# Four written-out tables that order some 680 steps on four engines, replaced by other orders of the same steps

## The chip, the cores and the metric

The kernel runs on one NeuronCore of a Trainium2 chip. The metric is the device time of one execution in microseconds (us). TensorE (PE) has two levels of clock, 1.2 and 2.4 GHz, and the profile shows which share of full speed was granted. Beside it work VectorE (DVE), ScalarE (ACT), GpSimd (POOL) and SyncE (SP), which issues nearly all DMAs. Each engine runs its own list of instructions strictly in order, and waits at semaphores for the others.

## The reference

One layer of a vision tower over 32 images: 36 patches and a class token each (T = 37 tokens), C = 192 channels. Cut to what matters:

```
h = patches @ W                        # 36 tokens of 192, plus cls_tok
h = h + attn(layernorm(h))
h = h + moe(layernorm(h))

attn(x):  hn = ln(x); k, v = hn @ Wk.T, hn @ Wv.T; sr = sigmoid(hn @ Wr.T)
          y = bi_wkv(decay / T, first / T, k, v)   # two scans over the tokens, one each way, with a running maximum
          x = x + sr * y @ Wo.T
          hn = ln(x); x = x + sigmoid(hn @ Wr_f.T) * (relu(hn @ Wk_f.T)**2 @ Wv_f.T)
moe(x):   4 of 16 experts per token, out of the best 2 of 4 groups
          out = sum_e c[e] * ((silu(x @ gWg[e]) * (x @ gWu[e])) @ gWd[e]) + shared expert of width 192
```

## The kernel before

The images are cut into four groups of 6, 10, 10 and 6 images (222, 370, 370 and 222 tokens), numbered 0 to 3. Each group goes through the same tracks, written as Python generators that stop (`yield`) after each named step:

- **W**, the weights: 16 pieces are loaded into a ring of four buffers (`raw`, which lies in the tile `gates`, so its DMAs read `gates<-in_w_...`). ACT rounds a piece (`hi_...`, L367) and DVE subtracts (`lo_...`, L534 in `dve_low_parts`). A buffer is loaded again only when DVE has done the piece that was in it. The pieces are `cls mask k v r rf up0 up1 router sgu egu0` to `egu5`.
- **F**, the front: `tok` (patch embedding on PE, copied by ACT at L399), `var1`, `ln1` (normalized by ACT at L375), `tr1` (transposed by PE, written as `stack` and `full` by ACT at L387, low part by DVE at L598), `k v r`, then on DVE the two scans of the maximum `scan0 scan1` (L620), `e1 sb top sub`, the exponentials on ACT (`exps` L436 and `weights`), `sa` (L642), four scans `ab`, `weigh own sum sum2 den`, `recip` (L668, two instructions) and `z` (L672 to L676). PE then does `o` and DVE `x1` (L682).
- **M**, the middle: `var2 ln2 tr2 rf`, six pairs `up`/`mix` (PE L841 into PQ, ACT relu and square, PE L861 into PF), `h1` (L712), `var3 ln3 tr3`, `logits` (PE L851, L854, DVE L724), `scores groups rank chosen routed` (DVE L728 to L769, ends in `c_pad`).
- **C** and the expert gates: PE `cT` (L983) transposes the coefficients, ACT copies them (L511), SP writes them to DRAM (L296) and reads them back 24 times across partitions (L305). SP's order is fixed in its block: `patches(3)`, `gates_across(1)`, `store(0)`, `gates_across(2)`, `store(1)`, and so on.
- **G, Y, S**, the experts' first half, 14 units: PE gate `g` and value `v`, ACT silu `e` (L500), DVE product `s` (L789). `v` of a unit waits for `e` of the unit before it, `g` for `s` of two before it. **X**: DVE multiplies by the gates (`x`, L798). **D**: PE's second half `d` (L861 into PA). `X:end` (L804) adds to `h1`, then `store`.

In `dve_mid`, `h1` of group g waits until the output of group g-2 is stored, since they share a buffer:

```
            if g >= 2:
                v.wait_ge(out_stored[g - 2], 16 * GROUP[g - 2].tiles)
```

And on PE `tok` of group 2 waits for the last part of M0's `tr3`, as both use PF. The order in which each engine takes the steps of all tracks is written out in the tables `PE_ORDER`, `ACT_ORDER`, `DVE_ORDER` and `POOL_ORDER`; `advance` runs each generator on to the named step. A step that has several stops of one name (four `ab`, three `sub`, two `weigh`) is run to its next stop of that name, and what is left of it goes along with the track's next entry. `F1:o` below means step `o` of group 1.

Of the kernel before, what the change touches and what calls it, by code (L numbers as in the profile page):

```python
# [79 lines left out]
def build(nc, A):  # L80
    ctx = ExitStack()
    with ctx:
# [265 lines left out]
        def _(pool):  # L348
# [6 lines left out]
            def root(n, g, cols):  # L355
                G = GROUP[g]
                pool.wait_ge(var_ready[n], at(var_ready[n], g, 1))
                nc.gpsimd.tensor_tensor(small[n]["rstd"][0:G.tp, 0:cols, 0:G.tiles], small[n]["var"][0:G.tp, 0:cols, 0:G.tiles],  # L358
                                        minus_half[0:G.tp, 0:cols, 0:G.tiles], ALU.pow).then_inc(pool_rstd[n], 1)

            for n, g in POOL_ORDER:
                root(n, g, 2 if n == 1 else 1)
# [647 lines left out]
def _order(*parts):  # L1010

    return [tuple(e.split(":")) for part in parts for e in part.split()]


POOL_ORDER = [(1, 0), (1, 1), (2, 0), (3, 0), (2, 1), (1, 2), (3, 1), (1, 3), (2, 2), (3, 2), (2, 3), (3, 3)]
PE_ORDER = _order(
# [15 lines left out]
)  # L1032
ACT_ORDER = _order(
# [10 lines left out]
)  # L1044
DVE_ORDER = _order(
# [16 lines left out]
)  # L1062


# [73 lines left out]
```

## Time and profile before

| | |
|---|---|
| time, median of 3 runs | 291.76 us (290.15 to 292.57) |
| the profiled execution's own time | 292.57 us |
| its span | 290.7 us |
| PE busy | 236.9 us (82%) |
| DVE busy | 204.8 us (70%) |
| ACT busy | 143.5 us (49%) |
| POOL busy | 15.5 us (5%) |

The span is the profile's stretch from first to last instruction; 1.9 us of the time lie around it. The mean granted clock of the span was 0.91.

### The profile page before, as it was taken

The numbers are of one execution on the slowest core, as the hardware profiler recorded it, in microseconds if no ns is written. First come the engines' busy times: TensorE is split into PE (matmuls) and PEld (weight loads), VectorE is DVE, ScalarE is ACT, GpSimd is POOL, SyncE is SP. The second block draws the span as 40 slices with busy tenths as digits, with TensorE's granted clock in tenths as the row PEclk, the third lists the DMA queues.
The fourth block names the chain that finished last, engine by engine and source line by source line (L and its number), as shares of the span: only waits on it lengthen the run. The fifth ranks groups of instructions, "written<-read, shape, count | busy, mean of one in ns | idle before, by whom it ended". The sixth has DMA issues, their size and how long they took to land.

```text
span 290.7 us, 4373 instructions
## 1 busy us (share of the span) xinstructions
PE 236.9 (82%) x1460; PEld 223.0 (77%) x1460; DVE 204.8 (70%) x501; ACT 143.5 (49%) x298; POOL 15.5 (5%) x25
## 2 busy tenths in 40 slices
PE   1393138486487999998999999999999399999994
PEld 1282137375376889988999899999999399999993
DVE  4369988999899579999995899688310546544343
ACT  2378825867216978754267885422551122212220
POOL 4101002000101100001110000100000000000000
PEclk9868557959669999999999999999999689999999
DMA  5664065300000540000002620000353000004300
GB/s 154 198 206 144 11 236 157 114 0 0 0 2 3 103 116 2 1 2 0 3 0 82 180 81 0 3 1 0 76 179 105 0 0 1 2 15 106 86 25 26
DMA packets 12985, 17.60 MB, mean 61 GB/s; under 512 B 2321, under 2 KB 10916, under 8 KB 12836
## 3 DMA queue, kind: packets, MB, share of 16 engines
q1 hardware_dynamic: 12692, 17.22, 20.6%
q8 instruction: 12, 0.20, 0.3%
q10 hardware_dynamic: 272, 0.11, 0.1%
q14 instruction: 9, 0.07, 0.1%
HBM read 16.33 MB, written 0.99 MB: 60 GB/s over the span
## 4 chain that ended last, share of the span: by engine, by line
PE 43%; DVE 32%; issue 16%; ACT 5%; DMA 2%; POOL 2%; POOLq 0%; SPq 0%; DVEq 0%; ACTq 0%
PE PA L861 10%; PE PG L841 9%; PE PF L861 8%; PE PG L843 6%; DVE S L647 4%; DVE mx L620 3%; DVE S L652 2%; DVE stats L570 2%; DMA w_tok<-in_w_tok 2%; ACT norm L375 2%; PE PG L861 2%; DVE K L668 2%; DVE mx L637 2%; POOL rstd L358 2%; PE PF L869 1%
## 5 line engine op out<-in xcount | busy, mean ns | idle before, releaser
L841 PE MATMUL PG<-stack,hi_egu 128*128 128x222 f32 (+1 forms) x288 | 61.5, 322 | 0.6 <-DVE hid L789 0.5
L500 ACT ACTIVATE act<-PG,columns 128x222 f32<-128x222 f32 (+3 forms) x56 | 27.8, 504 | 57.2 <-PE PG L843 52.6
L789 DVE SCALAR_TENSOR_TENSOR hid<-PG,columns,act 128x222 f32<-128x222 f32 (+3 forms) x52 | 26.9, 525 | 37.5 <-PE PG L843 19.3
L861 PE MATMUL PA<-w_ed,hid 128*124 128x192 f32 (+1 forms) x240 | 46.6, 335 | 7.0 <-DVE hid L798 6.8
L841 PEld LDWEIGHTS PG<-stack,hi_egu 128*128 128x128 f32 x288 | 46.3, 193 | 1.7 <-issue 1.3
L861 PEld LDWEIGHTS PA<-w_ed,hid 128*124 128x124 f32 (+1 forms) x240 | 39.3, 186 | 8.8 <-issue 8.4
L843 PE MATMUL PG<-stack,lo_egu 128*128 128x222 f32 (+1 forms) x192 | 42.9, 305 | 0.0
L843 PEld LDWEIGHTS PG<-stack,lo_egu 128*128 128x128 f32 x192 | 32.1, 191 | 0.0
L861 PE MATMUL PF<-w_down,mix_hid 128*124 128x192 f32 (+1 forms) x120 | 24.3, 334 | 0.4 <-ACT mix_hid L477 0.2
L358 POOL TENSOR_TENSOR rstd<-var,minus_half 112x2 f32<-112x2 f32 (+3 forms) x12 | 12.4, 1033 | 212.4 <-DVE var L578 212.4
L798 DVE TENSOR_TENSOR hid<-hid,gates 128x222 f32<-128x222 f32 (+1 forms) x48 | 20.9, 462 | 1.6 <-DMA gates<-c_rows 1.2
L861 PEld LDWEIGHTS PF<-w_down,mix_hid 128*124 128x124 f32 (+1 forms) x120 | 19.9, 187 | 1.0 <-ACT mix_hid L477 1.0
L869 PE MATMUL PF<-columns,norm 124*128 124x124 f32 (+1 forms) x54 | 8.7, 299 | 11.6 <-ACT norm L375 11.6
L841 PE MATMUL PQ<-stack,hi_up 128*128 128x222 f32 (+1 forms) x72 | 17.0, 347 | 0.8 <-ACT relu L471 0.8
L375 ACT ACTIVATE norm<-h,shift,rstd 124x192 f32<-124x192 f32 (+1 forms) x20 | 9.6, 537 | 15.0 <-DVE shift L584 15.0
L869 PEld LDWEIGHTS PF<-columns,norm 124*128 124x128 f32 (+1 forms) x54 | 6.7, 158 | 13.3 <-issue 6.9
L647 DVE TENSOR_TENSOR_SCAN S<-E,S 128x333 f32<-128x333 f32 (+1 forms) x16 | 16.1, 1065 | 0.1
L471 ACT ACTIVATE relu<-PQ 128x222 f32<-128x222 f32 (+1 forms) x24 | 10.0, 415 | 10.3 <-PE PQ L843 10.1
L841 PEld LDWEIGHTS PQ<-stack,hi_up 128*128 128x128 f32 x72 | 12.0, 207 | 2.8 <-issue 2.5
L861 PE MATMUL PF<-w_tok,pat 128*112 128x192 f32 (+1 forms) x28 | 8.6, 482 | 6.5 <-DMA w_tok<-in_w_tok 6.4
L861 PEld LDWEIGHTS PF<-w_tok,pat 128*112 128x112 f32 (+1 forms) x28 | 7.3, 278 | 6.9 <-DMA w_tok<-in_w_tok 6.4
L668 DVE RECIPROCAL K<-K 128x222 f32<-128x222 f32 (+3 forms) x8 | 12.0, 1526 | 0.1
(190 smaller groups left out, 425.0 us busy)
## 6 DMA issues: line engine op xcount, KB each, us to landing
gates<-in_w_egu SPq DMA_DIRECT2D x6, 512.0 KB, 8.0
gates<-c_rows SPq DMA_DIRECT2D x16, 138.8 KB, 2.9
gates<-c_rows SPq DMA_DIRECT2D x16, 92.5 KB, 2.7
gates<-c_rows SPq DMA_DIRECT2D x16, 83.2 KB, 2.6
w_ed<-in_w_ed SPq DMA_DIRECT2D x1, 1152.0 KB, 6.2
gates<-c_rows SPq DMA_DIRECT2D x16, 55.5 KB, 2.5
gates<-in_w_up SPq DMA_DIRECT2D x2, 384.0 KB, 3.9
pat<-in_patches SPq DMA_DIRECT2D x2, 370.0 KB, 4.4
```

What stands on the lines that cost most here:

```text
L358: nc.gpsimd.tensor_tensor(small[n]["rstd"][0:G.tp, 0:cols, 0:G.tiles], small[n]["var"][0:G.tp, 0:cols, 0:G.tiles], minus_half[0:G.tp, 0:co ...
L375: last = nc.scalar.activation(norm[n][0:G.tp, t, :], x[0:G.tp, t, :], ACT.Identity, bias=small[n]["shift"][0:G.tp, col, t:t + 1], scale=sm ...
L471: nc.scalar.activation(relu[:, 0:G.n], PQ[:, 0:G.n], ACT.Relu).then_inc(act_relu, 1)
L500: nc.scalar.activation(act[0:prt, n % 2, 0:G.n], PG[0:prt, 2 * n % 3, 0:G.n], ACT.Silu, bias=bias).then_inc(act_silu, 1)
L647: step(V_.tensor_tensor_scan(run(x, d), run(E1[:, d * WK:d * WK + wk], d), run(x, d), 0.0, ALU.mult, ALU.add))
L668: step(V_.reciprocal(K[:, s], K[:, s]))
L789: V_.scalar_tensor_tensor(out, PG[0:prt, bank, 0:G.n], bias, act[0:prt, i, 0:G.n], ALU.add, ALU.mult).then_inc(mul_done, 1)
L798: V_.tensor_tensor(out, out, gates[:, n - SCH, 0:G.n], ALU.mult).then_inc(hid_ready, 1)
L841: mm(out, w_hi[:, slot, cols], x[:, p, 0:G.n], start=(p == 0), stop=False, skip_group_check=True)
L843: last = mm(out, w_lo[:, p, cols], x[:, p, 0:G.n], start=False, stop=(p == 1), skip_group_check=True)
L861: last = mm(tile_out(P, G, t), src[:, G.ts[t]:G.ts[t] + G.tp], w, start=start and t != 1, stop=stop, skip_group_check=True)
L869: last = nc.tensor.transpose(P[:, k, G.ts[t]:G.ts[t] + G.tp], norm[n][0:G.tp, t, 64 * k:64 * k + 128], ident32[0:G.tp, 0:G.tp])
```

## The change

Nothing is changed but the four tables: the same steps stand in another order. Each step keeps its waits, so the result of the computation is the same. The diff, cut to its beginning in three of the tables:

```diff
-POOL_ORDER = [(1, 0), (1, 1), (2, 0), (3, 0), (2, 1), (1, 2), (3, 1), (1, 3), (2, 2), (3, 2), (2, 3), (3, 3)]
+POOL_ORDER = [(1, 0), (1, 1), (2, 0), (3, 0), (1, 2), (2, 1), (3, 1), (1, 3), (2, 2), (3, 2), (2, 3), (3, 3)]
...
-    "W:cls W:mask W:k F0:tok F0:ln1 W:v F0:tr1 W:r W:rf W:up0 W:up1 F0:k F0:x0 F0:v F1:tok F0:r F0:exps F0:weights W:router",
+    "W:cls W:mask W:k W:v W:r F0:tok W:rf F0:ln1 W:up0 W:up1 W:router W:sgu F0:tr1 F0:k F0:x0 F0:v F1:tok W:egu0 W:egu1",
+    "W:egu2 F0:r F0:exps F0:weights F1:ln1 F1:tr1 W:egu3 W:egu4 F1:k W:egu5 M0:ln2 F1:x0 F1:v M0:tr2 F1:r F1:exps F1:weights",
...
+    "W:egu3 F0:x1 M0:var2 F1:scan0 M0:ln2 W:egu4 W:egu5 F1:scan1 F1:e1 F1:sb M0:tr2 F1:top F1:sub F1:sa F1:ab F1:ab F1:ab",
```

The two lines with a plus in the middle are ACT's, the last one is DVE's; they show the pieces of the weights (`W:`) moved ahead. Three places follow, as the built kernels have them.

**ScalarE, first instructions.** `hi_...` are the pieces of W, `h_0` is `F0:tok`, `norm` is `F0:ln1`, `stack` and `full` are `F0:tr1`. Before:

```order
L367 ACTIVATE hi_k<-gates 128x512
L399 ACTIVATE h_0<-PF 112x384
L375 ACTIVATE norm<-h_0,shift,rstd 112x192 x2
L367 ACTIVATE hi_v<-gates 128x512
L387 ACTIVATE stack<-PF,columns 128x222
L387 ACTIVATE full<-PF,columns 128x222
L387 ACTIVATE stack<-PF,columns 64x222
L387 ACTIVATE full<-PF,columns 64x222
L367 ACTIVATE hi_r<-gates 128x512
L367 ACTIVATE hi_rf<-gates 128x384
L367 ACTIVATE hi_up<-gates 128x768 x2
```

ScalarE, the same place, now:

```order
L367 ACTIVATE hi_k<-gates 128x512
L367 ACTIVATE hi_v<-gates 128x512
L367 ACTIVATE hi_r<-gates 128x512
L399 ACTIVATE h_0<-PF 112x384
L367 ACTIVATE hi_rf<-gates 128x384
L375 ACTIVATE norm<-h_0,shift,rstd 112x192 x2
L367 ACTIVATE hi_up<-gates 128x768 x2
L367 ACTIVATE hi_router<-gates 128x32
L367 ACTIVATE hi_sgu<-gates 128x768
L387 ACTIVATE stack<-PF,columns 128x222
L387 ACTIVATE full<-PF,columns 128x222
```

Seven pieces of the weights after `k` now stand ahead of `F0:tr1`, where one stood; three more (`egu0` to `egu2`) stand ahead of `F0:r` and `F0:exps`.

**TensorE, from M0:tr3 to the first expert unit.** L869 is `M0:tr3`, L851 and L854 `M0:logits`, `w_tok` and `hi_cls` `F2:tok`, `w_o` `F1:o`, `hi_sgu` `G0:g0`. Before:

```order
L869 MATMUL PF<-columns,norm 128x112 x4
L851 MATMUL PQ<-hi_router,stack_0 112x16 x3
L854 MATMUL PQ<-lo_router,stack_0 112x16 x2
L851 MATMUL PQ<-hi_router,stack_0 112x16 x3
L854 MATMUL PQ<-lo_router,stack_0 112x16 x2
L861 MATMUL PF<-w_tok,pat 124x192 x6
L861 MATMUL PF<-hi_cls,hi_mask 124x192 x3
L861 MATMUL PF<-w_o,Zm 124x192 x3
L861 MATMUL PF<-w_o,Zt 124x192 x3
L841 MATMUL PG<-stack_0,hi_sgu 96x222 x3
```

TensorE, the same place, now:

```order
L869 MATMUL PF<-columns,norm 128x112 x4
L861 MATMUL PF<-w_tok,pat 124x192 x6
L861 MATMUL PF<-hi_cls,hi_mask 124x192 x3
L851 MATMUL PQ<-hi_router,stack_0 112x16 x3
L854 MATMUL PQ<-lo_router,stack_0 112x16 x2
L851 MATMUL PQ<-hi_router,stack_0 112x16 x3
L854 MATMUL PQ<-lo_router,stack_0 112x16 x2
L841 MATMUL PG<-stack_0,hi_sgu 96x222 x3
L843 MATMUL PG<-stack_0,lo_sgu 96x222 x2
```

`F2:tok` has moved ahead of `M0:logits`, and `F1:o` behind the first expert units.

**VectorE, around F2:x1.** L728 and L729 are `M1:scores`, L764 to L769 the end of `M1:routed`, L682 and L685 `F2:x1`, `hid_s` is `S1:s0`. Before:

```order
L728 TENSOR_SCALAR sc<-sc 124x48
L729 TENSOR_TENSOR sfc<-sc,router_rows 124x48
L584 SCALAR_TENSOR_TENSOR shift<-mv,rstd 112x2x2
L682 TENSOR_TENSOR x<-x,PF 124x384
L682 TENSOR_TENSOR x<-x,PF 124x192
L685 TENSOR_TENSOR base<-h_0,x 124x576
L798 TENSOR_TENSOR hid<-hid,gates 128x222
L570 BN_STATS stats<-x 124x6 x3
L555 MEMSET spare_v 128x1
L573 BN_AGGR mv<-stats 124x2 x3
L578 TENSOR_SCALAR var<-mv 124x3
L789 SCALAR_TENSOR_TENSOR hid_s<-PG,columns,act 96x370
```

VectorE, the same place, now:

```order
L764 SCALAR_TENSOR_TENSOR sc<-left,sc 124x48
L765 TENSOR_REDUCE cnt<-sc 124x3
L766 TENSOR_SCALAR cnt<-cnt 124x3
L767 RECIPROCAL cnt<-cnt 124x3
L769 SCALAR_TENSOR_TENSOR c_pad<-sc,cnt 124x3x16
L682 TENSOR_TENSOR x<-x,PF 124x384
L682 TENSOR_TENSOR x<-x,PF 124x192
L685 TENSOR_TENSOR base<-h_0,x 124x576
L584 SCALAR_TENSOR_TENSOR shift<-mv,rstd 112x2x2
L789 SCALAR_TENSOR_TENSOR hid_s<-PG,columns,act 96x370
```

All of M1's routing now stands ahead of `F2:x1`, where only `scores` stood; `M2:var2` (L570 to L578) follows `S1:s0` instead of preceding it.

## Rows read from the trace of the kernel before

**Rows 1.** Busy time by stretch: engines' busy us, granted clock, DMA share, GB/s
```profile
20.00:88.30 68.30, 38.80 (x189) 34.04 (x188) 62.69 (x124) 39.06 (x84) 4.23 (x3) 0.73 0.23 77
...
105.00:147.50 42.50, 40.94 (x273) 38.47 (x272) 41.01 (x82) 25.64 (x52) 2.35 (x3) 1.00 0.06 13
148.20:225.00 76.80, 76.12 (x491) 73.51 (x489) 48.99 (x140) 42.64 (x91) 1.54 (x2) 1.00 0.23 67
225.00:230.30 5.30, 0.03 (x1) 0.07 (x1) 3.50 (x12) 0.98 (x2) 0.69 (x1) 0.79 0.00 2
230.30:235.00 4.70, 4.70 (x17) 4.62 (x18) 1.51 (x4) 0.45 (x2) 0.00 (x0) 0.51 0.00 0
```

**Rows 2.** DMA issues, at 10.26 and at 19.73 us: KB, us to landing
```profile
gates<-in_w_up SPq DMA_DIRECT2D x1, 384.0 KB, 4.5
...
gates<-in_w_egu SPq DMA_DIRECT2D x1, 512.0 KB, 11.4
```

**Rows 3.** Stretches while the weights load; the last two columns are DMA
```profile
17.00:25.00 8.00, 6.64 (x38) 5.74 (x38) 6.45 (x9) 6.46 (x17) 0.00 (x0) 0.82 0.88 295
25.00:32.00 7.00, 0.41 (x4) 0.23 (x3) 6.70 (x22) 5.93 (x14) 1.51 (x1) 0.62 0.07 26
```

**Rows 4.** ScalarE in order of time: start, us, line, what, idle before
```profile
14.97 0.54 ACT L387 ACTIVATE stack<-PF,columns 128x222 fp32r<-128x222 f32 x1 [0.27 <-PE PF L869]
...
26.00 1.04 ACT L436 ACTIVATE E<-E,columns 128x444 f32<-128x444 f32 x2
...
32.41 1.06 ACT L367 ACTIVATE hi_egu<-gates 128x1024 fp32r<-128x1024 f32 x1 [0.16 <-DMA gates<-in_w_egu]
```

**Rows 5.** VectorE in order of time, front of groups 0 and 1
```profile
21.91 0.85 DVE L620 TENSOR_TENSOR_SCAN mx<-dec_f,K 128x333 f32<-128x333 f32 x1 [1.30 <-ACT K L418]
...
29.23 0.84 DVE L642 TENSOR_TENSOR S<-S,V 128x666 f32<-128x666 f32 x1
...
40.65 0.27 DVE L676 TENSOR_TENSOR Zt<-K,E 64x111 f32<-64x111 f32 x1
...
50.41 1.29 DVE L620 TENSOR_TENSOR_SCAN mx<-dec_b,K 128x555 f32<-128x555 f32 x1
```

**Rows 6.** TensorE in order of time, M0:logits, F2:tok and G0:g0
```profile
77.89 0.73 PE L851 MATMUL PQ<-hi_router,stack 128*112 128x16 f32 x3 [1.01 <-DVE stack L598]
...
79.78 4.18 PE L861 MATMUL PF<-w_tok,pat 128*124 128x192 f32 x12
83.89 0.93 PE L861 MATMUL PF<-hi_cls,hi_mask 33*124 33x192 f32 x3
```

**Rows 7.** VectorE in order of time, M0:ln3 to M0:routed
```profile
74.71 2.46 DVE L668 RECIPROCAL K<-K 128x370 f32<-128x370 f32 x1
77.08 0.75 DVE L598 TENSOR_TENSOR stack<-PF,stack 128x222 fp32r<-128x222 f32 x2
...
80.41 1.23 DVE L534 TENSOR_TENSOR lo_egu<-gates,hi_egu 128x1024 fp32r<-128x1024 f32 x1
...
84.05 0.17 DVE L728 TENSOR_SCALAR sc<-sc 112x32 f32<-112x32 f32 x1
...
88.14 0.19 DVE L769 SCALAR_TENSOR_TENSOR c_pad<-sc,cnt 112x32 f32<-112x32 f32 x1
```

**Rows 8.** VectorE in order of time, F2:scan0 and S1:s0
```profile
104.99 1.31 DVE L620 TENSOR_TENSOR_SCAN mx<-dec_f,K 128x555 f32<-128x555 f32 x1 [1.66 <-ACT K L418]
...
146.86 0.60 DVE L789 SCALAR_TENSOR_TENSOR hid_s<-PG,columns,act 96x370 f32<-96x370 f32 x1
```

**Rows 9.** SyncE's DMA issues around the gates of group 2, and M3:h1 on VectorE
```profile
203.93 0.31 SPq L296 DMA_DIRECT2D c_rows<-hid_s  x1
...
218.99 1.28 SPq L313 DMA_DIRECT2D out<-h  x3
```

**Rows 10.** In order of time, D2:cT on TensorE and M3:h1 on VectorE
```profile
202.91 0.48 PE L983 MATMUL PQ<-columns,c_pad 124*113 124x124 f32 x3
...
225.85 0.55 DVE L712 SCALAR_TENSOR_TENSOR gate_r<-gate_r,PF 112x384 f32<-112x384 f32 x1 [6.20 <-DMA out<-h]
```

76 rows, old and new, of tables (ACT_ORDER, DVE_ORDER, PE_ORDER) are left out of this document.

## The prediction

> **What bounds the kernel now.** I read the busy time by stretch first [rows 1]. From 20 to 88.3 us TensorE works 38.8 of 68.3 us, and VectorE 62.7: the front of groups 0 and 1 and the splitting of the weights hang on VectorE. From 105 to 147.5 us both are near full (40.9 and 41.0 of 42.5). From 148.2, where unit 2 of group 1's experts begins on TensorE, to 225 us TensorE has 76.1 of 76.8 us. Then comes one hole: from 225 to 230.3 it does nothing, and from 230.3 to 235 it runs at the lower clock (0.51 granted). So the questions are how late TensorE reaches that point at 148.2, for from there on its work is the same and has no gaps to give back, and whether the hole stays.
>
> The skill's page Perfetto Trace Analysis (Trainium skill, section Identifying the Most-Contended Engine) wants TensorE judged by its weight loads and not by its matmuls, since these are pipelined. The row has 73.5 us of weight loads for 76.1 of matmuls in that stretch [rows 1]; by the matmuls 0.7 us of a delay could be won back there, by the page's measure up to 3.3. The sum below wins nothing back.
>
> The profiled execution took 292.57 us for a span of 290.7, 1.9 around it, and is 0.8 above the median of the three. All sums go from its span.
>
> **Step 1, the first stack: 2.9 us late.** ScalarE now takes `up0`, `up1`, `router` and `sgu` before `F0:tr1`. Loads are issued when the ring's buffers come free, and `v` is split earlier, so `up1` and what follows need not wait as they did. `up0` lands at 10.26 + 4.5 = 14.8 us as before [rows 2]; behind it come `up1`, `down`, `router` and `sgu`, 1,360 KB, at the 295 GB/s that flow when the queue is full [rows 3]: 4.7 us, so `sgu` lands at 19.5 and, after some 0.9 of ScalarE's rounding, `F0:tr1` starts at 20.4 instead of 14.97 [rows 4]. In the trace 6.9 us lie between it and `F0:scan0` at 21.91 [rows 5]. The four copies alone (0.54 each) are 2.1 of these; but TensorE's `F1:tok`, which now runs while ScalarE waits, filled part of the rest. Between 2.1 and 6.9 I take 4.4, as copies, split, K's matmuls and K's copy are all needed. That puts `F0:scan0` at 24.8, or 2.9 late (0.6 to 5.4).
>
> **Step 2, the exponentials: 4.6 late.** `egu0` to `egu2` stand ahead of `F0:r` and `F0:exps` on ScalarE, 1.06 us each [rows 4]. `exps` goes from 26.00 [rows 4] to 26.0 + 2.9 + 3.2 = 32.1 and ends at about 33.8. VectorE's `sa`, which follows it, goes from 29.23 [rows 5] to 33.8. All of that if the pieces have landed. They may not: from 25 to 32 us only 0.07 of the DMA engines' time was busy, at 26 GB/s, about one engine of sixteen [rows 3], and `egu0` took 11.4 us to land [rows 2]. One transfer sits on one engine, and the shares of the others queue behind it. It should be `w_sd`, 113 partitions and 170 KB: 6.5 us at 26 GB/s. With it now starting at 19.5, `egu2` lands at about 30.0, when ScalarE asks for it at 30.1; at 11.4 us after its issue it would be 30.6, 0.5 more.
>
> The Trainium skill's page DMA: Bandwidth & Descriptors (section Why a DMA increments its semaphore by 16 and not by 1) says that the number of engines is the largest up to 16 that divides the outer dimension. 113 is a prime, so one engine, which is what the row shows.
>
> **Step 3, F0:z: 6.8 late.** Two things are put between `sa` and `z` on VectorE: `F1:tr1`, 1.1 us, and `egu0`, 1.2; the router piece (0.1) goes. 40.65 [rows 5] becomes 47.4, and TensorE's `F0:o` and `F1:k` behind it are as late.
>
> **Step 4, F1:scan1: 7.7 late.** `egu1`, `egu2` and `egu3` now run on VectorE while TensorE does `F0:o` and `F1:k`, and hide there. `F1:scan0` used to start about 1.4 after K was there, as `egu1` stood before it; that goes. But `egu4` and `egu5` stand between the two scans, 2 x 1.23 [rows 7]. 50.41 [rows 5] + 6.7 - 1.4 + 2.5 = 58.1. Up to `M0:h1` and `den` VectorE's list is the same but for places of short steps, and was full, so these are 7.7 late too.
>
> **Step 5, M0:routed: 12.8 late.** Before, `M0:ln3` was done at 74.7, and `recip` (2.46) came behind it; now it comes before: 74.7 + 7.7 + 2.5 = 84.9. From there to the split of `tr3` it is 77.08 + 0.75 - 74.7 = 3.1 as in the trace [rows 7]: 88.0. `F2:tok` waits for that split, and stands before `logits` now: 83.89 + 0.93 - 79.78 = 5.0, `logits` 1.9 [rows 6], so 94.9. VectorE idles through it, since the three splits of 1.23 that it did there have been done. Then `F2:var1` (1.5) and 88.14 + 0.19 - 84.05 = 4.3 from `scores` to the end of `routed` [rows 7]: 101.1 instead of 88.3. `F1:x1` follows in both orders, and the chain from it over `M1:tr2`, `F2:tr1` and `F2:k` has the same links: `F2:scan0` goes from 104.99 [rows 8] to 117.8. The gates of group 0 no longer wait for `egu5`, but VectorE reaches `X0:x2` only behind `M1:tr2`, so nothing comes of it.
>
> **Step 6, S1:s0: 4.8 more.** All of M1's routing now stands before `F2:x1` and `S1:s0`: the 4.3 of M0's [rows 7] less 0.4 for `scores`, which stood there before, 3.9. `X0:end` itself is moved ahead too (0.6), `M2:var2` behind (-1.4). And VectorE waits, where S0 and X0 used to fill the holes: for `logits` 1.9 [rows 6], for ScalarE's tanh 0.4, for `tr3` some 0.9. Of the old 1.5 idle (42.5 - 41.0 [rows 1]) I give all back. 3.9 + 0.6 - 1.4 + 3.2 - 1.5 = 4.8. `S1:s0` goes from 146.86 [rows 8] to 164.5, ends at 165.1, and `G1:g2` on TensorE waits for it: 148.2 becomes 165.1, **16.9 late**. TensorE alone would be there at 117.8 + 40.9 + 0.5 + its `cT` = 159.9 (11.7 late), the lower bound of this step.
>
> **Step 7, the hole goes: 7.6 won.** `M3:h1` starts at 225.85 after 6.2 us of waiting for the store of group 1 [rows 10]. SyncE issues that store at 218.99, behind the 24 gate loads of group 2, whose turn came with `C2:cT` at 203.93 [rows 9]. From `D2:cT` on TensorE at 202.91 [rows 10] to `h1` that is 22.9 us, fixed by SyncE's queue. The new order puts more of TensorE's work between `D2:cT` and the end of `M3:mix5`: 16.7 us before (225.85 - 6.2 - 202.91 is 16.7), and now also `G1:v13`, `F3:o`, `D2:d1`, `D2:d0`, `D2:d2` and `G2:g3`: 0.8 + 1.3 + 2.0 + 1.0 + 0.8 = 5.9. That makes 22.6, and the wait is 0.3. Saved: 5.3 idle, and of the 4.7 us at half clock half, 2.3 [rows 1].
>
> **Sum.** 290.7 + 16.9 - 5.3 - 2.3 = 300.0 span, + 1.9 = 301.9 for the profiled kind, 301.1 beside the median.
>
> **The rivals.** *TensorE sets step 6.* If M1's chain isn't last there, only 11.7 of 16.9 stand: 295.9. For it: 40.9 of 42.5 us busy; against: the chain `logits`, routing, `x1` has no cover.
> *The hole stays.* If M3's mixes run faster than counted, or another wait takes the place (`F3:o` has been moved to just before `M3:tr2`, so `x1`, `var2`, `ln2` are covered by 5.3 us of TensorE's work for some 4.2): 301.1 + 7.6 = 308.7.
> *Faster: VectorE loses nothing.* Splitting a piece early is no more work than splitting it late. If ScalarE finds its pieces landed, and VectorE fills each wait of steps 1 to 5, only the moved work of step 6 is left, 3.1 us, against 7.6 won: 290.7 + 3.1 - 7.6 = 286.2, or 287.3 beside the median. The mechanism is work-conserving order, its place the front until 88 us; it decides as soon as TensorE reaches `G1:g2` less than 7.6 late. Against it: VectorE is busy 62.7 of 68.3 us there, so 5.6 of idle time cannot absorb waits, and `F2:tok` before `logits` is no matter of filling.
> *The change does nothing:* the tables are read by `advance`, and the built order differs; at most gains and losses cancel, 289 to 294.7.
>
> **How the numbers follow.** Forecast 0.63 (297 to 305 of its own), TensorE sets step 6 0.15, hole stays 0.10, faster 0.07, cancelled 0.05. A change under 1% can't be told from none by these measurements. Slower by over 1% is above 294.7: 0.63 + 0.15 + 0.10 = 0.88; within 0.05; faster 0.07. For the range I go from 295, which takes in step 6's lower bound, to 308, which takes in step 1's upper bound and a second spell of half clock while TensorE waits for VectorE.
>
> **What would show it.** Right: on ScalarE a wait for a weight's DMA of 2 us or more before 20 us; `F0:scan0` near 24.8, `F1:scan1` near 58, M0's `c_pad` near 101, VectorE idle for 5 to 7 us before `M0:logits`; `G1:g2` near 165; no wait for `out<-h` over 1 us at `M3:h1`. Wrong: `c_pad` before 95, which breaks steps 1 to 5; or TensorE idle over 3 us between `G1:g2` and `M3:mix5`, a new stall that I don't count.

## The result and the profile after

The changed kernel takes 302.84 us in the median of 4 runs (301.81 to 303.68), the kernel before 291.91. The ratio is 1.0382, with a 95% interval of [1.0327, 1.0438]: slower. The profiled execution took 301.7 us for a span of 299.9, 9.2 over the span of before. The medians lie further apart, by 10.9: the execution profiled before was the longest of its four, and the one profiled now is shorter than all four of the changed kernel. Spans and instants below are of profiled executions.

Stretches of the profile after, cut near the same events as [rows 1] (the end of M0's `c_pad`, `F2:scan0`, the end of `S1:s0`, the last us before `M3:h1`): length, then busy time of TensorE matmul, its weight loads, VectorE, ScalarE, GpSimd, the granted clock, the DMA share and GB/s.

```profile
20.00:98.30 78.30, 40.56 (x211) 35.88 (x210) 65.27 (x135) 43.33 (x92) 4.64 (x4) 0.72 0.17 61
98.30:117.00 18.70, 15.60 (x97) 15.11 (x98) 9.01 (x28) 9.60 (x20) 0.85 (x1) 0.82 0.36 86
117.00:166.40 49.40, 42.92 (x272) 39.74 (x270) 43.37 (x101) 25.32 (x52) 1.94 (x2) 0.97 0.01 1
166.40:240.00 73.60, 72.77 (x473) 70.98 (x474) 48.02 (x127) 42.72 (x93) 2.40 (x3) 1.00 0.23 70
```

The first stretch is 10.0 us longer than its like in [rows 1], and VectorE's busy time there grew by only 2.6: the rest is waiting. The third is 6.9 longer (49.4 against 42.5). VectorE works 2.4 more there and stands 6.0 instead of 1.5. In the fourth TensorE is full again (72.77 of 73.60).

ScalarE in order of time (start, duration, line, what; in brackets the idle time before it and what ended it), which answers to [rows 4]:

```profile
11.01 0.63 ACT L367 ACTIVATE hi_r<-gates 128x512 fp32r<-128x512 f32 x1 [2.16 <-DMA gates<-in_w_r]
...
18.91 0.84 ACT L367 ACTIVATE hi_sgu<-gates 128x768 fp32r<-128x768 f32 x1 [0.57 <-DMA gates<-in_w_sgu]
19.66 0.52 ACT L387 ACTIVATE stack<-PF,columns 128x222 fp32r<-128x222 f32 x1
...
27.92 1.06 ACT L367 ACTIVATE hi_egu<-gates 128x1024 fp32r<-128x1024 f32 x1 [0.65 <-DMA gates<-in_w_egu]
...
32.14 1.04 ACT L436 ACTIVATE E<-E,columns 128x444 f32<-128x444 f32 x2
```

The first line shows one wait that is new with this order: the engine stands at `hi_r` for 2.16 us until its DMA lands, with `F0:tok`, `F0:ln1` and `F0:tr1` queued behind; `tr1` starts 4.7 us later than in [rows 4], the exponentials 6.1 later.

VectorE in order of time, which answers to [rows 5] and [rows 7]:

```profile
24.10 0.85 DVE L620 TENSOR_TENSOR_SCAN mx<-dec_f,K 128x333 f32<-128x333 f32 x1 [2.03 <-ACT K L418]
...
33.93 0.86 DVE L642 TENSOR_TENSOR S<-S,V 128x666 f32<-128x666 f32 x1 [1.35 <-ACT S L437]
...
47.46 0.27 DVE L676 TENSOR_TENSOR Zt<-K,E 64x111 f32<-64x111 f32 x1
...
57.54 1.31 DVE L620 TENSOR_TENSOR_SCAN mx<-dec_b,K 128x555 f32<-128x555 f32 x1
...
92.28 0.19 DVE L724 TENSOR_TENSOR sc<-PQ,router_rows 112x32 f32<-112x32 f32 x1 [5.35 <-PE PQ L854]
...
98.11 0.19 DVE L769 SCALAR_TENSOR_TENSOR c_pad<-sc,cnt 112x32 f32<-112x32 f32 x1
```

The slip is 2.2 us at `F0:scan0`, 4.7 at `sa`, 6.8 at `F0:z`, 7.1 at `F1:scan1`, and after the new 5.35 us of standing ahead of `L724` it is 10.0 at `c_pad`.

The middle and the end: VectorE at `F2:scan0`, `F2:x1` and `S1:s0`, TensorE at `G1:g2` and `D2:cT`, then `M3:h1`, which answers to [rows 8] and [rows 10]:

```profile
116.78 1.31 DVE L620 TENSOR_TENSOR_SCAN mx<-dec_f,K 128x555 f32<-128x555 f32 x1 [1.95 <-ACT K L418]
...
164.21 0.82 DVE L682 TENSOR_TENSOR x<-x,PF 124x384 f32<-124x384 f32 x2 [0.76 <-PE PF L861]
...
165.81 0.59 DVE L789 SCALAR_TENSOR_TENSOR hid_s<-PG,columns,act 96x370 f32<-96x370 f32 x1
...
166.55 0.75 PE L841 MATMUL PG<-stack,hi_egu 128*128 128x370 f32 x3 [0.37 <-DVE hid_s L789]
...
218.49 0.57 PE L983 MATMUL PQ<-columns,c_pad 124*113 124x124 f32 x3
...
241.14 0.55 DVE L712 SCALAR_TENSOR_TENSOR gate_r<-gate_r,PF 112x384 f32<-112x384 f32 x1 [7.68 <-PE PF L861]
```

`M3:h1` comes 22.65 us behind `D2:cT`, about as before (22.94), but the brackets now name TensorE, which worked through the whole of it. The store itself is no earlier: SyncE issues it at 234.53, 16.0 us behind `D2:cT`, as before (218.99, 16.1). In the kernel of experiment 7, which is the changed kernel but for one load, `h1` comes 22.79 us behind `D2:cT` (216.58) and the brackets name the store again, with TensorE just as busy:

```profile
239.37 0.55 DVE L713 SCALAR_TENSOR_TENSOR gate_r<-gate_r,PF 112x384 f32<-112x384 f32 x1 [7.81 <-DMA out<-h]
```

So the store and the last mix end nearly together, and which of them is named is a matter of some 0.1 us. The store's wait is covered by TensorE's work, not taken away, and what tells the two kernels apart is TensorE, which stands 5.32 us here before and not at all now. From `D2:cT` to the end it is 81.4 us instead of 87.8.

### The profile page after: what moved, and what is told of

Its sections match the earlier page's. It is cut to its first block, busy times and chain, and to the rows that moved or that the text cites. A ratio compares the mean times of both kernels' runs of the same rounds, so it can differ in the third digit from the quotient of the medians.

```text
span 299.9 us, 4369 instructions
## 1 busy us (share of the span) xinstructions
PE 235.0 (78%) x1460; PEld 223.1 (74%) x1460; DVE 206.1 (69%) x501; ACT 143.9 (48%) x298; POOL 15.4 (5%) x25
## 4 chain that ended last, share of the span: by engine, by line
PE 56%; DVE 20%; ACT 8%; issue 6%; DMA 6%; POOL 1%; SPq 1%; DVEq 0%; ACTq 0%; POOLq 0%
PE PG L841 15%; PE PA L861 13%; PE PG L843 9%; PE PF L861 9%; DMA gates<-in_w_egu 4%; PE PQ L841 3%; DVE S L647 2%; PE PQ L843 2%; DMA gates<-in_w_cls 2%; DVE K L668 1%; PE PF L869 1%; DVE stats L570 1%; DVE stack L598 1%; PE PQ L851 1%; PE PF L841 1%
## 5 line engine op out<-in xcount | busy, mean ns | idle before, releaser
L861 PEld LDWEIGHTS PA<-w_ed,hid 128*124 128x124 f32 (+1 forms) x240 | 38.6, 183 | 3.3 <-issue 3.1
L798 DVE TENSOR_TENSOR hid<-hid,gates 128x222 f32<-128x222 f32 (+1 forms) x48 | 21.8, 465 | 1.0
L841 PE MATMUL PQ<-stack,hi_up 128*128 128x222 f32 (+1 forms) x72 | 16.7, 343 | 6.0 <-ACT relu L471 6.0
L861 PEld LDWEIGHTS PF<-w_down,mix_hid 128*124 128x124 f32 (+1 forms) x120 | 20.5, 191 | 1.0 <-ACT mix_hid L477 1.0
L869 PE MATMUL PF<-columns,norm 124*128 124x124 f32 (+1 forms) x54 | 8.9, 303 | 15.2 <-ACT norm L375 15.0
L869 PEld LDWEIGHTS PF<-columns,norm 124*128 124x128 f32 (+1 forms) x54 | 7.1, 162 | 16.5 <-issue 9.3
L598 DVE TENSOR_TENSOR stack<-full,stack 128x222 fp32r<-128x222 f32 (+3 forms) x16 | 7.4, 460 | 8.4 <-ACT full L387 8.3
```

The costliest lines, as they stand in the source:

```text
L598: V_.tensor_tensor(low, src[part, k, 0:G.n], out[part, k, 0:G.n].bitcast(F32), ALU.subtract).then_inc(stack_ready[n], 1)
L798: V_.tensor_tensor(out, out, gates[:, n - SCH, 0:G.n], ALU.mult).then_inc(hid_ready, 1)
L841: mm(out, w_hi[:, slot, cols], x[:, p, 0:G.n], start=(p == 0), stop=False, skip_group_check=True)
L861: last = mm(tile_out(P, G, t), src[:, G.ts[t]:G.ts[t] + G.tp], w, start=start and t != 1, stop=stop, skip_group_check=True)
L869: last = nc.tensor.transpose(P[:, k, G.ts[t]:G.ts[t] + G.tp], norm[n][0:G.tp, t, 64 * k:64 * k + 128], ident32[0:G.tp, 0:G.tp])
```

## The experiments

The tables are long, so each diff shows only the steps that move, in their order.

**1. The weights' splits back.**

```diff
 ScalarE
- W:k W:v W:r F0:tok W:rf F0:ln1 W:up0 W:up1 W:router W:sgu F0:tr1 ... W:egu0 W:egu1 W:egu2 F0:r F0:exps
+ W:k F0:tok F0:ln1 W:v F0:tr1 W:r W:rf W:up0 W:up1 ... F0:exps F0:weights W:router W:sgu W:egu0 W:egu1
 VectorE
- F0:z W:egu1 W:egu2 W:egu3 F0:x1 ... M0:ln2 W:egu4 W:egu5 F1:scan1 ... M0:tr3 M0:logits
+ F0:z F0:x1 M0:var2 W:egu0 F1:scan0 M0:ln2 W:egu1 F1:scan1 ... M0:tr3 W:egu2 W:egu3 W:egu4 M0:logits
```

> The changed kernel with one part undone: the weights' splits on ScalarE and VectorE stand again where the kernel before has them (egu4 and egu5 far back), but VectorE's splits of egu2, egu3 and egu4 are put into its idle stretch of 5.35 us ahead of the product of row norm and logits (L724), and M0:logits stays where the change puts it, behind F2:tok. Theory (the waits for the weights' DMAs in the first 50 us are 6.8 of the 9.1 us that the profile after is longer): F0:scan0 begins at about 21.9 instead of 24.1, M0's h1 near 71 instead of 78.2, c_pad of M0 near 91 instead of 98.1, the three splits of 3.5 us cost nothing in their hole, and the span is about 292.8 instead of 299.9. Rival (the queue of TensorE or of VectorE behind it is the bound after all, as the order of M1 and F2 sets it): S1:s0 hardly moves and the span stays at 297 or more.

Ratio 1.0238 [1.0184, 1.0292], span 296.5: better than the changed kernel by 3.4 us, not by 7.1. `F0:scan0` is at 21.86 and `M0:h1` at 73.45 (78.23 after, 71.05 before). So the weights' places are 4.8 of the 7.2 us at `M0:h1`: the waits for their DMAs together with the splits' own time on engines that had no room for it, which this run does not part. Of the 4.8, 1.8 are lost again between `M0:h1` and `c_pad` (95.09), and at the end 3.4 are left. VectorE in this kernel and TensorE under it:

```profile
82.20 4.20 PE L861 MATMUL PF<-w_tok,pat 128*124 128x192 f32 x12 [1.22 <-DVE stack L598]
...
89.27 0.19 DVE L724 TENSOR_TENSOR sc<-PQ,router_rows 112x32 f32<-112x32 f32 x1 [3.59 <-PE PQ L854]
```

From the start of `F2:tok` to `L724` it is 7.1 us, in the changed kernel 5.3. The clock was the difference:

```profile
82.20:89.00 6.80, 6.80 (x25) 6.18 (x25) 3.47 (x3) 0.71 (x2) 0.00 (x0) 0.50 0.00 0
```

Here the whole of it ran at 0.50 granted, the lower level of 1.2 GHz. In the changed kernel the first 1.3 us did, and then it was 0.77 on average:

```profile
86.90:88.20 1.30, 1.21 (x4) 1.21 (x5) 0.04 (x1) 0.00 (x0) 0.00 (x0) 0.50 0.00 0
88.20:92.20 4.00, 4.00 (x24) 3.67 (x23) 0.00 (x0) 0.71 (x2) 0.00 (x0) 0.77 0.00 0
```

**2. M0:logits first.**

```diff
 TensorE and ScalarE
- F2:tok M0:logits
+ M0:logits F2:tok
```

> The changed kernel with one part undone: M0:logits stands ahead of F2:tok again on TensorE and on ScalarE. Theory (VectorE's 5.35 us ahead of L724 are F2:tok's 4.1 us on TensorE, which went ahead of the logits): the wait ahead of L724 falls to about 1.5, c_pad of M0 comes 3.5 to 4 us earlier (near 94.4), and the span is 296 to 297. Rival (F2:tok is then what is late, and x1 or scan0 of F2 waits for it, or TensorE's clock takes the gain back): c_pad comes early, F2:scan0 stays near 116.8, and the span is 299 to 300.

Ratio 1.0463 [1.0394, 1.0531], span 300.3. `L724` came 3.5 us earlier, at 88.76, and `c_pad` 1.2 later, at 99.29: the rival, in a form I hadn't named. VectorE's next step is `F2:var1`, which needs `F2:tok`; it stood there 4.61 us with `M0:scores` behind it.

```profile
88.76 0.19 DVE L724 TENSOR_TENSOR sc<-PQ,router_rows 112x32 f32<-112x32 f32 x1 [2.13 <-PE PQ L854]
...
93.56 0.88 DVE L570 BATCH_NORM_STATS2 stats<-h 124x6 f32<-124x192 f32 x3 [4.61 <-ACT h L399]
```

**3. x1 of F2 early.**

```diff
 VectorE
- M1:scores M1:groups M1:rank M1:chosen F3:var1 M1:routed F2:x1 F3:ln1 S1:s0 M2:var2
+ M1:scores F2:x1 M2:var2 M1:groups M1:rank M1:chosen F3:var1 M1:routed F3:ln1 S1:s0
 TensorE
- M1:logits F3:tok G1:g0 G1:v0 F2:o
+ M1:logits F3:tok F2:o G1:g0 G1:v0
```

> The changed kernel with one part undone: F2's x1 and M2's var2 stand right behind M1:scores on VectorE instead of behind M1's routing, and F2:o stands right behind F3:tok on TensorE. Theory (M1's routing, from L712 at 146.2 to L769 at 163.3, now stands ahead of x1 and with it ahead of S1:s0 and G1:g2): G1:g2 starts about 4.8 us earlier, near 161.7, and the span is about 295; with the spell of low clock at 159 to 162 gone too it is 6.6 earlier and 293.3. Rival (TensorE's queue sets G1:g2, as it is busy 42.9 of the 49.4 us before it, or M1's c_pad does): G1:g2 comes at most 1 us earlier and the span is 299 or more.

Ratio 1.06 [1.0525, 1.0675], span 307.6: the worst of all, and neither theory. `F2:o` waits in the code for `F3:tok` to be copied out, since they share a bank, so `F2:x1` could start at 163.41 only, 0.8 earlier than in the changed kernel, and M1's routing now stood behind it:

```profile
163.41 0.82 DVE L682 TENSOR_TENSOR x<-x,PF 124x384 f32<-124x384 f32 x2 [3.72 <-PE PF L861]
...
171.76 0.96 PE L983 MATMUL PQ<-columns,c_pad 124*113 124x124 f32 x3 [5.07 <-DVE c_pad L769]
```

The edit had moved `x1` ahead of what feeds it, so it says nothing for or against the mechanism.

**4. The three together.** The edits of 1, 2 and 3 in one table.

> The changed kernel with the three parts of the other kernels undone at once (weights' splits back, M0:logits ahead of F2:tok, x1 of F2 ahead of M1's routing). Theory (the three causes are apart and their sizes add, except that the splits of egu2 to egu4 find only 1.7 us of hole ahead of L724 and so cost 1.8): 299.9 - 7.1 - 1.8 - 4.8 = about 286 as the span, below the kernel before (290.7), since the wait of 7.6 us before M3's h1 that the kernel before has for the stores of h stays gone. Rival (the hole comes back as soon as D2's gates are early, since SyncE's queue is the same, or TensorE's work of 72.8 in 73.6 us behind G1:g2 sets the end): 289.5 or more, near the kernel before.

Ratio 1.0467 [1.0368, 1.0567], span 304.6. It carries the flaws of 2 and 3 (`L724` at 85.01, but `c_pad` at 94.80; M1's `c_pad` at 168.96), so it says nothing of whether the causes add. Experiments 10 and 11 cut the change elsewhere, and there the parts can be added.

**5. The kernel before with early weights.**

```diff
 the kernel before, ScalarE and VectorE: the splits at the changed kernel's places, but on VectorE
- M0:ln2 W:egu1 F1:scan0 F1:scan1
+ M0:ln2 W:egu4 W:egu5 F1:scan0 F1:scan1
```

> The kernel before with one part of the change done alone: the splits of the weights on ScalarE and VectorE stand at the places of the changed kernel. Theory (each engine stands still at a split whose weights have not landed, and what is queued behind it goes late): F0:scan0 begins near 24.1 instead of 21.9, F0's z ends near 47.4, M0's h1 comes near 77; from there 3.5 us of splits are gone from VectorE's queue behind F1:z, and the span is about 293 to 294.5, 2.5 to 4 over the kernel before. Rival (the engines' slack takes it up): c_pad of M0 within 1 us of the kernel before, and the span 290 to 291.5.

Ratio 1.0319 [1.0275, 1.0363], span 298.7, 8.0 over before: the direction was right, the size too small. ScalarE stands 8.23 us for the DMA of `egu4`, as in the changed kernel (8.42), and VectorE meets the last two pieces ahead of `F1:scan0`:

```profile
50.63 1.06 ACT L367 ACTIVATE hi_egu<-gates 128x1024 fp32r<-128x1024 f32 x1 [8.23 <-DMA gates<-in_w_egu]
...
57.97 1.23 DVE L534 TENSOR_TENSOR lo_egu<-gates,hi_egu 128x1024 fp32r<-128x1024 f32 x1 [0.24 <-ACT hi_egu L367]
59.11 1.31 DVE L620 TENSOR_TENSOR_SCAN mx<-dec_f,K 128x555 f32<-128x555 f32 x1
```

`M0:h1` comes at 81.03, 10.0 late; behind it 3.1 us are won back up to `c_pad` (13.95 against 17.09), where three splits (3.6 us) are gone. So moving the splits alone, with no other step moved, is enough to make this kernel 8.0 us slower. It does not say that they are 8.0 of the change: with the steps of F1 and M0 moved too, `M0:h1` is 7.2 late and not 10.0, while experiment 1, which undoes them, wins 4.8. The parts of the front depend on each other and do not add.

**6. The store of h first.**

```diff
 the kernel before, SyncE
-            gates_across(2)
-            store(1)
+            store(1)
+            gates_across(2)
```

> The kernel before with one thing altered on SyncE: the store of h of the block before is issued ahead of the wait for the gates' source rows of D2, not behind it. Theory (the 7.6 us that M3's h1 waits come from the store's place behind D2's gates in SyncE's queue): the wait ahead of M3's h1 goes, and the span is about 283. Rival (the gates then queue behind the store's packets and X2 waits for them instead): D2's gates land some 2.7 us later, TensorE waits for them, and the span is 286 to 291.

Ratio 0.9756 [0.9714, 0.9798], 284.65 us, span 282.1: faster than both kernels. The stores are issued at 205.70 instead of 218.99, `M3:h1` waits for nothing and starts 16.8 us behind `D2:cT`, not 22.9:

```profile
205.70 1.14 SPq L313 DMA_DIRECT2D out<-h  x3
206.89 0.41 SPq L296 DMA_DIRECT2D c_rows<-hid_s  x1
...
218.79 0.56 DVE L712 SCALAR_TENSOR_TENSOR gate_r<-gate_r,PF 112x384 f32<-112x384 f32 x1
```

The gates' source rows are issued 3.0 us later (206.89 against 203.93), and nobody waits for them; TensorE is busy all the time, at the full clock:

```profile
202.00:245.00 43.00, 43.00 (x279) 42.06 (x279) 20.08 (x64) 15.77 (x35) 0.69 (x1) 1.00 0.20 61
```

From `D2:cT` to the end this kernel needs 80.1 us, the one before 87.8: the hole is worth 7.7.

**7. w_sd in two DMAs.**

```diff
 the changed kernel, SyncE and TensorE
-            unsplit("sd")
+            sp.dma_start(whole["sd"][0:112, :, :], A["w_sd"][0:112]).then_inc(whole_in["sd"], 16)
+            sp.dma_start(whole["sd"][112:113, :, :], A["w_sd"][112:113]).then_inc(whole_in["sd"], 16)
...
-                    pe.wait_ge(whole_in["sd"], 16)
+                    pe.wait_ge(whole_in["sd"], 32)
```

> The changed kernel with one transfer altered: the weights w_sd of 113 partitions are loaded by two DMAs, of 112 partitions and of one, instead of by one. Theory (the one DMA runs on a single DMA engine at about 26 GB/s and what is queued behind it on the ring comes late): the waits of ScalarE for egu0, egu1 and egu2 (0.65, 0.18 and 0.19 us) go, exp begins about 1 us earlier, and the span is about 299. Rival (the weights are late by their own bytes): ScalarE's waits and the span of 299.9 stay.

ScalarE's three waits for `egu0` to `egu2` (0.65, 0.18 and 0.19 us) are gone (one group of three, no wait), exp begins at 30.60 instead of 32.14, and `M0:h1` comes at 77.11 instead of 78.23. From 21 to 25 us, 409 GB/s flow instead of 322. The stretches of the changed kernel:

```profile
21.00:25.00 4.00, 3.89 (x25) 2.96 (x23) 1.39 (x4) 2.36 (x8) 0.00 (x0) 1.00 0.92 322
25.00:29.00 4.00, 1.35 (x10) 1.19 (x10) 3.77 (x14) 3.26 (x8) 0.00 (x0) 0.95 0.68 259
```

ScalarE's group in this kernel, in order of time:

```profile
26.98 2.95 ACT L368 ACTIVATE hi_egu<-gates 128x1024 fp32r<-128x1024 f32 x3
```

And this kernel's stretches:

```profile
21.00:25.00 4.00, 3.23 (x23) 2.72 (x23) 1.46 (x3) 2.36 (x7) 0.00 (x0) 1.00 1.03 409
25.00:29.00 4.00, 1.35 (x10) 1.19 (x10) 3.77 (x15) 3.94 (x10) 0.00 (x0) 1.00 0.30 127
```

The local cause is shown. In the time it is too small to be told: ratio 1.0366 [1.0296, 1.0436] against 1.0382, span 298.0. The Trainium skill's page DMA: Bandwidth & Descriptors (section Why a DMA increments its semaphore by 16 and not by 1) says that a DMA uses the largest number of engines up to 16 that divides its outer dimension, which is 1 for 113 and 16 for 112. By that rule 112 plus 1 partitions go faster than 113 in one piece; the 409 GB/s against 322 agree.

**8. Both edits in the kernel before.** The diffs of 6 and 7.

> The kernel before with both alterations, the store of h ahead of D2's gates and w_sd loaded by two DMAs. Theory: the wait ahead of M3's h1 goes as with the store alone, the weights' early landing changes nothing since no engine of the kernel before waits for w_sd, and the span is about 283, equal to the store alone. Rival: the earlier weights move the first 50 us too, and it is 1 us or more below the store alone.

Ratio 0.9776 [0.9723, 0.9828], 284.58 us against 284.65: nothing on top of the store alone, as expected.

**9. The junction of M0 and F2.**

```diff
 TensorE, ScalarE: M0:logits ahead of F2:tok, as in 2
 VectorE
- M0:logits F2:var1 M0:scores M0:groups M0:rank F2:ln1 M0:chosen M0:routed F1:x1 ... M1:ln2 S0:s2
+ M0:logits M0:scores M0:groups M0:rank M0:chosen M0:routed F1:x1 ... M1:ln2 F2:var1 S0:s2 M1:tr2 F2:ln1
 GpSimd
- (3, 0), (1, 2), (2, 1)
+ (3, 0), (2, 1), (1, 2)
```

> The changed kernel with the junction between M0 and F2 undone as a whole: M0:logits ahead of F2:tok as with the logits alone, and now also F2:var1 and F2:ln1 behind M0:routed on VectorE, GpSimd and ScalarE, so that M0's routing does not wait for F2:tok. Theory (with the logits alone L724 came 3.5 us earlier but VectorE stood 4.6 us at F2:var1, which waits for F2:tok): c_pad of M0 comes at about 94.6 instead of 98.1, F2:scan0 between 111.5 and 113.3 instead of 116.8, D2:cT near 214.5, and the span is 294.6 to 296.4. Rival (F2:tok is then late for F2:ln1, tr1 and K, and TensorE for scan0): c_pad early, but scan0 at 116 to 117 and the span 299 or more.

Ratio 1.0442 [1.0394, 1.0491], span 302.8: the rival. M0's `c_pad` comes at 93.44, 4.7 earlier than in the changed kernel, and `F2:scan0` at 118.00, 1.2 later. `F1:x1` waits for `F1:o`, which stands behind `F2:tok`, and so comes only 1.1 us earlier (97.12 against 98.22). Behind it the edit made a new hole: `F2:ln1` now stands on ScalarE ahead of two silus, and TensorE stands 2.09 us for them.

```profile
97.12 0.82 DVE L682 TENSOR_TENSOR x<-x,PF 124x384 f32<-124x384 f32 x2 [3.48 <-PE PF L861]
...
108.66 1.42 ACT L375 ACTIVATE norm<-h,shift,rstd 124x192 f32<-124x192 f32 x3 [0.91 <-DVE shift L584]
...
110.61 0.59 PE L841 MATMUL PG<-stack,hi_egu 128*128 128x222 f32 x3 [2.09 <-ACT act L500]
```

So of the 4.7 us at `c_pad` only 1.1 reach `F1:x1`, as `F2:tok` is needed there too. What `F2:scan0` would gain without the new hole no run shows.

**10 and 11. The change cut in two at F2:scan0.**

```diff
 TensorE, ScalarE: up to F2:k; VectorE: up to F2:scan0; GpSimd: the order of the first part
 10: the changed kernel's order up to there, the order of the kernel before from there on
 11: the order of the kernel before up to there, the changed kernel's from there on
```

> The change cut in two at F2:scan0 on VectorE (F2:k on TensorE and ScalarE): the order of the changed kernel up to there, that of the kernel before from there on. Theory (the front's 11.8 us pass on whole, and the rest of the kernel before keeps its length, its wait of some 6 to 7.6 us before M3's h1 for the stores included): F2:scan0 near 116.8, S1:s0 near 158.7, D2:cT near 214.7, and the span is 290.7 + 11.8 = 302.5. Rival (the kernel before has slack behind F2:scan0 that takes up part, or the wait for the stores shrinks): 299 or less.

> The change cut in two at the same place, the other way: the order of the kernel before up to F2:scan0, that of the changed kernel from there on. Theory (front and rest add): F2:scan0 near 105, S1:s0 at 105 + 49.0 = 154, D2:cT near 206.7, no wait for the stores of h over 1 us at M3's h1, and the span is 299.9 - 11.8 = 288.1, which is 2.6 below the kernel before. Rival (TensorE's spells at the lower clock in the middle come from its late start and go too): 285 or less. Second rival (the hole comes back with the earlier D2:cT): 293 or more.

| instant, us | before | front of the change | rest of the change | after |
|---|---|---|---|---|
| M0's `c_pad` | 88.14 | 98.24 | 87.32 | 98.11 |
| `F2:scan0` | 104.99 | 116.90 | 104.59 | 116.78 |
| `S1:s0` | 146.86 | 158.77 | 155.31 | 165.81 |
| `D2:cT` | 202.91 | 214.76 | 208.02 | 218.49 |
| `M3:h1` | 225.85 | 237.05 | 230.69 | 241.14 |
| span | 290.7 | 302.4 | 289.4 | 299.9 |
| ratio to before | 1 | 1.0427 [1.0365, 1.049] | 1.0015 [0.9987, 1.0044] | 1.0382 [1.0327, 1.0438] |

The front's 11.9 us pass through whole: 11.9 at `S1:s0`, 11.85 at `D2:cT`, 11.7 at the end, with the wait for the stores still there:

```profile
237.05 0.55 DVE L712 SCALAR_TENSOR_TENSOR gate_r<-gate_r,PF 112x384 f32<-112x384 f32 x1 [5.58 <-DMA out<-h]
```

The rest of the change alone costs 8.85 us between `F2:scan0` and `S1:s0`, is 5.1 late at `D2:cT`, and has won that back at the end; its median of 291.89 us (10 runs) is that of before. In experiment 11 VectorE waits more at M1's routing than in the changed kernel, as TensorE ran at half clock there:

```profile
143.00:147.00 4.00, 3.87 (x19) 3.84 (x20) 0.79 (x5) 0.24 (x1) 0.00 (x0) 0.59 0.00 0
147.00:151.00 4.00, 4.00 (x15) 3.20 (x14) 3.56 (x28) 0.58 (x2) 0.00 (x0) 0.55 0.02 4
```

By the medians the halves add to 12.98 us (12.89 and 0.09), and the whole is 10.9; the 2.1 between them, within the scatter of up to 3 us among the runs of one kernel, stay open.

**12. Units ahead of M1's routing.**

```diff
 VectorE
- F3:var1 M1:routed F2:x1 F3:ln1 S1:s0 M2:var2
+ F3:var1 S1:s0 M1:routed F2:x1 F3:ln1 M2:var2
 TensorE
- G1:g1 G1:v1 D1:cT G1:g2 G1:v2 G1:g3
+ G1:g1 G1:v1 G1:g2 G1:v2 D1:cT G1:g3
```

> The changed kernel with S1:s0 ahead of M1:routed and F2:x1 on VectorE, and with D1:cT behind G1:g2 and G1:v2 on TensorE (its copy on ScalarE behind Y1:e2), so that G1:g2 no longer stands behind M1's routing in any queue. It puts the claim of step 6 to the test that VectorE's chain of M1 sets G1:g2. Theory now (TensorE itself, with logits, F3:tok, G1:g0, F2:o and G1:g1 behind M1:tr3, is only 0.4 us from being the bound): G1:g2 starts 0.8 to 1 us earlier, at about 165.7, and the span is 299 to 300. Rival (VectorE's chain of M1 is the bound and TensorE could be there at 160, as the lower bound of step 6 says): G1:g2 3 us or more earlier, the span 297 or less.

`F2:scan0` was 0.6 later than in the changed kernel by chance, and `G1:g2` started at 164.78, 1.8 earlier (2.3 with that taken off): between the two theories. It didn't last: TensorE stood 1.90 us at the next gate, and the time is the same (1.0383 [1.0335, 1.043], span 301.5).

```profile
164.78 0.67 PE L841 MATMUL PG<-stack,hi_egu 128*128 128x370 f32 x3
...
167.69 0.77 PE L841 MATMUL PG<-stack,hi_egu 128*128 128x370 f32 x3 [1.90 <-ACT act L500]
```

So VectorE's chain of M1 and TensorE's own queue come to `G1:g2` within 2.3 us of each other. With nothing of VectorE's waited for at `G1:g2`, it is still 16.6 later than in the kernel before (164.78 against 148.2), so the 11.7 late of step 6's lower bound was out of reach.

## Why the prediction came out as it did

The time was 301.1 us forecast and 302.84 measured, inside the range; the profiled span 300.0 and 299.9. That the spans agree to 0.1 us is luck: step 5 was 1.0 too high at `F2:scan0`, step 6 was 2.4 too low, and behind `G1:g2` 9.2 us were won (18.4 late, then 9.2) where 7.6 were forecast. The median came out 1.7 above the forecast, as the profiled execution was a short one.

**Steps 1 to 4, right within a microsecond.** Forecast and found: `F0:tr1` 20.4 and 19.66, `F0:scan0` 24.8 and 24.10, `sa` 33.8 and 33.93, `F0:z` 47.4 and 47.46, `F1:scan1` 58.1 and 57.54. Experiment 1 shows that the weights' places are the cause of 4.8 of the 7.2 us at `M0:h1`, experiment 5 that they suffice to make the kernel before slower. The other 2.4 go with the order of F1 and M0, but experiment 5 shows that the two depend on each other, and no run parts them further. The guess on `w_sd` is shown by experiment 7. (The terms of step 4 add to 58.2, not 58.1.)

**Step 5 is mis-sized: 12.8 late forecast, 10.0 at `c_pad`, 11.8 at `F2:scan0`.** Its own terms give 94.9 + 1.5 + 4.3 = 100.7 and not 101.1, so 0.4 of the 12.8 has no source. `F2:tok` and `logits` were costed at 5.0 and 1.9 [rows 6], from a stretch of the kernel before that ran at half clock:

```profile
77.80:84.80 7.00, 6.91 (x25) 6.25 (x25) 6.76 (x14) 0.23 (x1) 0.00 (x0) 0.51 0.00 0
```

They took 5.3 to `L724`, as the clock rose on the way, and the split of `tr3` ended 1.1 earlier than counted (86.9 against 88.0). From `c_pad` to `F2:scan0` it is 18.7 us, not the 16.85 of before: in the changed kernel TensorE waited 3.00 us for VectorE and then ran at half clock.

```profile
101.80:106.60 4.80, 4.79 (x19) 4.64 (x20) 0.37 (x2) 1.95 (x5) 0.42 (x1) 0.50 0.43 102
```

The mechanism was told too narrowly as well. In neither experiment 2 nor 9 did putting `logits` first win time: VectorE's `F2:var1` in the one, and `F1:x1` behind `F1:o` in the other, need `F2:tok` just as much. Part of it was the clock: `logits` and `F2:tok` together took 6.2 and 6.6 us there, against 5.3.

**Step 6 is mis-sized the other way: 4.8 forecast, 7.2 found** (49.0 us from `F2:scan0` to `S1:s0` against 41.9). Busy time grew by 2.4 (3.1 forecast), standing by 4.5 (1.7 forecast). I had missed that `F2:recip` and `F2:z` now stand ahead of `M1:h1` and no longer fill the waits behind it: `M1:h1` is 29.4 us behind `F2:scan0` instead of 24.4, and 5.0 is 2.47 + 1.30 for `recip` and 1.2 for `z`. This is read from the order and the rows; no run moves these two steps back alone. VectorE in the changed kernel:

```profile
140.35 2.47 DVE L668 RECIPROCAL K<-K 128x370 f32<-128x370 f32 x1
...
143.00 1.30 DVE L668 RECIPROCAL K<-K 128x185 f32<-128x185 f32 x1
...
146.20 0.81 DVE L712 SCALAR_TENSOR_TENSOR gate_r<-gate_r,PF 124x384 f32<-124x384 f32 x2
```

From `F2:scan0` to the split of M1's `tr3` experiment 11 takes 37.37 us, as the changed kernel does, and the kernel before 31.77, so this belongs to the order of the rest, not to the late front.

**Between `G1:g2` and `D2:cT`** 2.8 us came back (18.4 late, then 15.6). All of it is moved, not won: TensorE runs 330 matmuls there instead of 346, and the 16 are `G1:v13` (5) and `F3:o` (8), which now run behind `D2:cT`, and `D1:cT` (3), which now runs ahead of `G1:g2`. TensorE's busy time falls by 2.8, from 54.1 to 51.3, and its idle time does not fall. The page Perfetto Trace Analysis of the Trainium skill (section Identifying the Most-Contended Engine) has TensorE's headroom read from its weight loads, by which the prediction put up to 3.3 us to be won back against 0.7 by the matmuls. Nothing was won back there, so here the matmuls' row was nearer.

**Step 7, right.** `M3:h1` came 22.65 us behind `D2:cT` (22.6 forecast), with TensorE busy throughout; the store, forecast to end 0.3 later, ends within some 0.1 of it. Experiment 6 shows the cause by taking it away alone: 16.8 us from `D2:cT` to `h1` (16.7 forecast), 7.7 won (7.6 forecast). In the changed kernel the stretch from `D2:cT` to the end is shorter by 6.4, though it now holds the 2.2 us of `G1:v13` and `F3:o`: that is 8.6 won, 0.9 more than experiment 6 wins, and where this comes from is open. No run puts the store first in the changed kernel.

**The rivals.** *TensorE sets step 6* is out at its price of 11.7 late by experiment 12, though TensorE's queue is at most 2.3 us from being the last; *faster*, in which the front loses nothing, by experiment 10. *The hole stays* is out for the changed kernel, and is what experiment 10 looks like. *The change does nothing* is out by the result, though its second half alone (experiment 11) does just that.

So the 9.2 us of span are: front +11.8, from `F2:scan0` to `S1:s0` +7.2, given back up to `D2:cT` -3.4, from `D2:cT` to the end -6.4.

## What to carry to other kernels

Preparing data early costs nothing only if it has landed: on an in-order engine a step whose DMA is still under way holds all that is queued behind it, and experiment 7, which took away 1.0 us of such waits, had `M0:h1` 1.1 us earlier. Work put early on an engine that is already full costs its own length besides, as VectorE's 2.4 us of `egu4` and `egu5` between the two scans of F1. An order that fills holes in one place may have taken the filling from another: when a step moves, look at what it covered where it stood. And before reordering compute around a wait, read its releaser, and whether the engine that sets the pace stands still meanwhile: here one line moved in the store's queue made the kernel 2.4% faster, and the whole new order, which covers the same wait, made it 3.8% slower.

## What the runs showed of the hardware

From `F2:tok` to `L724` the same work of TensorE took 7.1 us where the granted clock stayed at 0.50 (experiment 1) and 5.3 where it rose on the way (the changed kernel). TensorE's order is the same in both, and in both the engine had stood for 6.7 us shortly before. A moved start can so gain or lose 1.8 us that no count of instructions shows. One transfer of 170 KB over 113 partitions held back what was queued with it: split in 112 and 1, the same stretch moved 409 GB/s instead of 322.
